# Linear attention with routed experts: closing the block without a GpSimd drain, preparing zT two steps ahead, and other PSUM banks for the last attention outputs

**Profiler page.** One profiled execution on the slowest core, in us unless ns is written; L12 is line 12 of the kernel. 1 busy time (PEld: TensorE's weight loads), 2 busy tenths in 40 slices (PEclk: granted clock), 3 DMA queues, 4 the chain that ended last, 5 costly groups with the idle time before them and its releaser, 6 DMA issues.

```text
span 178.2 us, 4632 instructions
## 1 busy us (share of the span) xinstructions
PE 141.5 (79%) x1106; PEld 129.9 (73%) x1106; DVE 114.7 (64%) x414; ACT 104.7 (59%) x332; POOL 102.0 (57%) x111
## 2 busy tenths in 40 slices
PE   0075697999895986985698979999999798999810
PEld 0065596989664865865697979999999788989710
DVE  4899748999756766875466545766676636645510
ACT  8488997994543464454464566776577544656500
POOL 7500002998672673663235627888788778887640
PEclk9999999999999999999999999999999999999995
DMA  5997000940087733442227865888888767744310
GB/s 143 340 302 335 7 0 5 342 144 4 15 240 212 218 108 89 104 104 78 76 79 201 251 197 134 156 162 168 178 163 163 158 144 143 124 37 44 35 39 0
DMA packets 18874, 24.24 MB, mean 136 GB/s; under 512 B 2625, under 2 KB 12993, under 8 KB 18721
## 3 DMA queue, kind: packets, MB, share of 16 engines
q1 hardware_dynamic: 13456, 19.50, 35.1%
q0 software_dynamic: 5392, 4.46, 18.3%
HBM read 17.59 MB, written 6.36 MB: 134 GB/s over the span
## 4 chain that ended last, share of the span: by engine, by line
PE 55%; DVE 19%; issue 7%; ACT 7%; another core or an unknown queue 4%; DVEq 2%; DMA 2%; POOLq 1%; POOL 1%; ACTq 0%
PE bank L632 20%; PE bank L644 19%; PE bank L592 4%; PE bank L602 3%; ACT xn L424 2%; PE bank L617 2%; PE bank L538 2%; PE bank L529 2%; DVE lane_neg L831 2%; DVE feat_q L907 2%; PE bank L624 2%; PE bank L610 2%; DMA x<-in_x 2%; DVE stats L694 1%
## 5 line engine op out<-in xcount | busy, mean ns | idle before, releaser
L493 ACT ACTIVATE hT<-bank,b 128x128 f32<-128x128 f32 x156 | 44.5, 369 | 35.4 <-PE bank L632 33.8
L365 POOL DMA_INDIRECT out<-rows,token_at x29 | 45.3, 1563 | 13.8 <-DVE rows L948 10.2
L350 POOL DMA_INDIRECT rows<-z_rows,token_at x32 | 30.4, 950 | 27.7 <-PE bank L632 12.9
L644 PE MATMUL bank<-w,hT 128*128 x312 | 43.3, 282 | 3.6 <-issue 2.0
L632 PE MATMUL bank<-zT,feat_k 128*128 128x128 f32 x312 | 42.6, 279 | 3.7 <-DVE zT L933 2.0
L632 PEld LDWEIGHTS bank<-zT,feat_k 128*128 128x128 f32 x312 | 37.8, 191 | 5.8 <-DVE zT L933 4.9
L644 PEld LDWEIGHTS bank<-w,hT 128*128 128x128 f32 x312 | 37.8, 191 | 5.4 <-issue 4.9
L381 POOL TENSOR_TENSOR feat_k<-feat_k,k_exp 128x256 f32<-128x256 f32 x16 | 14.4, 919 | 24.8 <-ACT k_exp L472 24.3
L933 DVE TENSOR_SCALAR zT<-xn,ln_g,ln_b 128x128 f32 x39 | 13.7, 352 | 9.0 <-issue 7.6
L948 DVE SCALAR_TENSOR_TENSOR rows<-y_own,weight,rows 128x128 f32 x39 | 13.7, 351 | 7.3 <-issue 4.3
L938 DVE TENSOR_TENSOR weight<-own,rows 128x1 f32<-128x1 f32 x39 | 6.4, 163 | 16.9 <-PE bank L644 11.4
(11 more groups left out here) (114 smaller groups left out, 236.3 us busy)
## 6 DMA issues: line engine op xcount, KB each, us to landing
feat_k<-in_w1T SPq DMA_DIRECT2D x39, 256.0 KB
z_rows<-xn SPq DMA_DIRECT2D x4, 528.0 KB, 5.8
w<-in_w2T SPq DMA_DIRECT2D x1, 2048.0 KB, 10.9
out<-x SPq DMA_DIRECT2D x8, 256.0 KB
x<-in_x SPq DMA_DIRECT2D x2, 768.0 KB, 7.3
x<-in_x SPq DMA_DIRECT2D x2, 256.0 KB, 2.9
b<-in_b SPq DMA_DIRECT2D x1, 512.0 KB, 6.3
rows<-z_rows,token_at POOLq DMA_INDIRECT x32
```

Source lines behind the costliest of these rows:

```text
L350: g.indirect_dma_start(out=rows[:, t, :], out_offset=None, in_=z_dram, in_offset=bass.IndirectOffsetOnAxis(ap=token_at[:, t:t + 1], axis=0 ...
L365: g.indirect_dma_start(out=out_rows, out_offset=bass.IndirectOffsetOnAxis(ap=token_at[:, t:t + 1], axis=0), in_=rows[:, t, 0:D], in_offset ...
L493: last = a.activation(hT[:, par, c * P:(c + 1) * P], bank[hidden_bank(s)][:, c * P:(c + 1) * P], ACT.Relu, bias=b1[:, c, bass.ds(e, 1)])
L644: last = t_.matmul(bank[y_bank(s)][:, 0:D], hT[:, par, c * P:(c + 1) * P], w2[:, bass.ds(e * (FC * D) + c * D, D)], start=(c == 0), stop=( ...
```

**Starting point.**

| | before |
|---|---|
| median of 3 runs (lowest to highest) | 180.81 us (180.78 to 182.89) |
| profiled execution, its time / its span | 179.98 us / 178.2 us |
| busy: PE, PE weight loads | 141.5 us (79%), 129.9 us (73%) |
| busy: DVE, ACT, POOL | 114.7 us (64%), 104.7 us (59%), 102.0 us (57%) |
| chain that ended last, by engine | PE 55%, DVE 19%, issue 7%, ACT 7% |
| chain, the two largest lines | PE L632 20% (`hidden`), PE L644 19% (`second`) |
| mean granted TensorE clock | 0.988 |

**Reference program.**

```python
xn = layernorm(x)
# attention, 16 heads of 8
q, k = elu(xn @ Wq.T) + 1, elu(xn @ Wk.T) + 1
v = xn @ Wv.T
kv = einsum('bnhd,bnhm->bhdm', k, v)
att = einsum('bnhd,bhdm->bnhm', q, kv) / (einsum('bnhd,bhd->bnh', q, k.sum(axis=1))[..., None] + 1e-6)
att = att.reshape(b, n, d) @ Wo.T
# experts: each token goes to the one of 8 whose centroid fits best
aff = xn @ centroids.T
e = argmax(aff, axis=1); alpha = sigmoid(aff[e])
h = relu(layernorm(xn, ln_g[e], ln_b[e]) @ w1[e].T + b1[e])        # 128 -> 512
ye = xn + h @ w2[e].T + b2[e]                                      # 512 -> 128
ffn = alpha * ye + (1 - alpha) * xn
out = x + att + ffn
```

**Modification.** Five things are changed. The block is made with `no_gpsimd_drain=True`. zT has three buffers instead of two; step s+2 is prepared in step s instead of step s+1, the first two are prepared ahead of the attention work of the last two batches, and VectorE loads its routing words one step earlier. The outputs of batches 13, 14 and 15 go to banks 1, 4 and 1, where it was 2, 1 and 4; batch 14 therefore waits for all heads, since bank 4 holds the last `num`. The second `hidden` group, which writes bank 2, waits for 12 residual adds instead of 14. On TensorE `num` stands ahead of `hidden` in the loop.

```diff
--- before.py
+++ after.py
@@ -49,6 +49,7 @@
     PER_WORD = 3
     TURN = 3
     LOOK = 3
+    ZT_RING = 3
     FFN_AT = NB
     G_TWO = (2, 5, 8, 11, 14)
     S_TWO = (3, 6)
@@ -153,7 +154,7 @@
         base_late = sb("base_late", [P, LATE, D])
         scaled = sb("scaled", [P, TURN, D])
         rowsT = xn
-        zT = sb("zT", [P, 2, P])
+        zT = sb("zT", [P, ZT_RING, P])
         hT = sb("hT", [P, 2, F])
         weight = sb("weight", [P, 2, 1])
         y_own = sb("y_own", [P, 2, D])
@@ -193,7 +194,7 @@
         turn_done, rowsT_ready, zt_ready, h_done, h_ready, y_done, y_own_ready, weight_ready, y_ready = (
             sem(n) for n in ("turn_done", "rowsT_ready", "zt_ready", "h_done", "h_ready", "y_done", "y_own_ready", "weight_ready", "y_ready"))
 
-        block = ctx.enter_context(nc.Block())
+        block = ctx.enter_context(nc.Block(no_gpsimd_drain=True))
 
         def chunk_of(t):
 
@@ -222,7 +223,7 @@
 
         def out_bank(b):
 
-            return bank[{NB - 2: 1, NB - 1: 4}.get(b, 2 if b % 2 else 6)]
+            return bank[{NB - 3: 1, NB - 2: 4, NB - 1: 1}.get(b, 2 if b % 2 else 6)]
 
         def w1_place(s):
 
@@ -613,6 +614,8 @@
             def out_project(b, par):
                 pe.wait_ge(ht_copied, b + 1)
                 wait_for(pe, base_ready, b - 1)
+                if b == NB - 2:
+                    pe.wait_ge(heads_ready, NB)
                 for j in range(TB):
                     mm = t_.matmul(out_bank(b)[:, j * D:(j + 1) * D], headsT[:, par, j * P:(j + 1) * P], wo[:, :],
                                    start=True, stop=True)
@@ -627,9 +630,9 @@
                 pe.wait_ge(zt_ready, s + 1)
                 pe.wait_ge(w1_in[s % W1_RING], 16 * (s // W1_RING + 1))
                 if s == 1:
-                    pe.wait_ge(base_ready, NB - 2)
+                    pe.wait_ge(base_ready, NB - 4)
                 for c in range(FC):
-                    last = t_.matmul(bank[hidden_bank(s)][:, c * P:(c + 1) * P], w1_now[:, s % W1_RING * FC + c, :], zT[:, par, :],
+                    last = t_.matmul(bank[hidden_bank(s)][:, c * P:(c + 1) * P], w1_now[:, s % W1_RING * FC + c, :], zT[:, s % ZT_RING, :],
                                      start=True, stop=True)
                 last.then_inc(h_done, 1)
 
@@ -669,10 +672,10 @@
                     project_q(j)
                 if 0 <= s + LOOK < NT:
                     turn_rows(s + LOOK)
+                if j - 1 < NB:
+                    num(j - 1, (j - 1) % 2)
                 if 0 <= s < NSTEP:
                     hidden(s, s % 2)
-                if j - 1 < NB:
-                    num(j - 1, (j - 1) % 2)
                 if 0 <= j - 2 < NB:
                     turn_heads(j - 2, j % 2)
                 if s >= 1:
@@ -926,11 +929,11 @@
                 two = x[:, b * TB:(b + 1) * TB, :]
                 v_.tensor_tensor(two, out_bank(b)[:, 0:TB * D].rearrange("p (j d) -> p j d", j=TB), two, ALU.add).then_inc(base_ready, 1)
 
-            def turned(s, par, e, tile):
+            def turned(s, e, tile):
 
                 dve.wait_ge(rowsT_ready, min(s + 1, NT))
-                wait_for(dve, h_done, s - 1)
-                v_.tensor_scalar(zT[:, par, :], one(rowsT, tile), ln_g[:, bass.ds(e, 1)], ln_b[:, bass.ds(e, 1)],
+                wait_for(dve, h_done, s - ZT_RING + 1)
+                v_.tensor_scalar(zT[:, s % ZT_RING, :], one(rowsT, tile), ln_g[:, bass.ds(e, 1)], ln_b[:, bass.ds(e, 1)],
                                  ALU.mult, ALU.add).then_inc(zt_ready, 1)
 
             def result(s, par, e, tile):
@@ -974,11 +977,13 @@
                 s = j - FFN_AT
                 if s >= 2:
                     result(s - 2, s % 2, steps.expert(s - 2), steps.tile(s - 2))
+                if -2 <= s < 0:
+                    turned(s + 2, steps.expert(s + 2), steps.tile(s + 2))
                 attention(j)
                 if s >= 2:
                     accumulate(s - 2, s % 2, steps.tile(s - 2))
-                if 0 <= s + 1 < NSTEP:
-                    turned(s + 1, (s + 1) % 2, steps.expert(s + 1), steps.tile(s + 1))
+                if 2 <= s + 2 < NSTEP:
+                    turned(s + 2, steps.expert(s + 2), steps.tile(s + 2))
                 if 0 <= s + LOOK + 2 < NT:
                     scale(s + LOOK + 2)
                 if 0 <= j - 3 < NB:
@@ -986,8 +991,8 @@
                 if s == NT - LATE:
                     for i in range(LATE):
                         add_base(i)
-                if 0 <= s + 2 < NSTEP:
-                    steps.word(s + 2)
+                if 0 <= s + 3 < NSTEP:
+                    steps.word(s + 3)
 
 
 def kernel(L0_attn_x, L0_attn_Wq, L0_attn_Wk, L0_attn_Wv, L0_attn_Wo, L0_ffn_centroids, L0_ffn_ln_g, L0_ffn_ln_b,
```

**Outcome.** New time over old: 0.9466, so faster.

| | before | changed |
|---|---|---|
| median of 10 runs (lowest to highest) | 181.69 us (180.19 to 182.89) | 171.55 us (171.20 to 174.78) |
| ratio to before, 95% interval | | 0.9466 (0.9418 to 0.9514) |
| profiled execution, its time / its span | 179.98 / 178.2 us | 171.08 / 169.4 us |

What follows compares the result with a forecast made beforehand. From about 90 us on TensorE was taken to bound the kernel, alternating two expert matmul groups; 2.6 - 0.2 + 0.8 + 2.5 = 5.7 us saved, 180.8 - 5.7 = 175.1 us, between 172.6 and 177.6.

Steps and rivals of the forecast that it cites:

- The hand-over: Attention to experts, 81 to 87 us: zT and residual-add gaps close, 1.12 + 1.50 = 2.6 us, less 0.2 for VectorE.
- the zT work that VectorE now does earlier: Two zT of 0.35 us before the last batches' feat_q and den; 0.2 us charged, as feat_q had 0.38 us idle.
- num ahead of hidden: At the hand-over, last num stood behind first hidden group though feat_q was ready at 81.27; credited within the 2.6 us.
- The later zT waits: Expert part after the hand-over: two steps of lead cover the other two zT waits, 0.9 us, counted as 0.8.
- The close of the block: After the last scatter SyncE waits 4.2 us; the drain's share estimated at 2.5 us, anywhere from 0.5 to 3.5.
- The waits for ScalarE's hT: TensorE's waits for hT in the expert part, 1.6 us, claimed to stay.
- GpSimd's scatters: Scatters run back to back at the later zT waits and may keep a little: 0.8 counted of 0.9 us.
- The way to a slower kernel: VectorE's last-batch chain lengthens beyond the gaps' gain, close costs as before: about 181.8 us; chance of slower 0.02.

**Why the direction was right and the gain was larger than forecast.**

The main cause of the measured gain is threefold. The drain at the close of the block: left out alone, it took the kernel before from 182.40 to 177.40 us (ratio 0.9758, 0.9696 to 0.9819), 3.9 us in the trace. The second step of lead of zT in the steady expert steps: taken back alone, it brought those 36 steps from 74.59 to 77.11 us, the 77.05 of before, and the ratio from 0.9466 to 0.9641 (0.9566 to 0.9716). The hand-over from attention to the experts: 8.26 us before, 5.76 after; of its parts only the banks and the place of num were taken back alone. Together 3.9 + 2.5 + 2.5 = 8.9 us, for a span that went from 178.2 to 169.4. The ratio gives 9.7 us, and 8.6 us when the changed kernel was measured again (0.9527, 0.9456 to 0.9599); what lies between that and the spans is within the scatter of the runs.

**The hand-over: right in size by luck, only partly in its reasons.** The prediction added two waits of TensorE, 1.12 us for zT and 1.50 us for the residual add, took off 0.2 for the zT work that VectorE now does earlier, and came to 2.4 us; 2.50 were measured. But the three changes that it credited are not alike. The banks, taken back alone, cost 0.8 us and not the 1.5 of the wait that they remove: with zT early that wait is 1.03 us, and without it TensorE's weight loads stand 0.26 us before turning the last heads and 0.15 us before the first `second` instead. And num ahead of hidden, counted as part of the gain, seems to cost time: with hidden in front again, the hand-over took 5.20 us where the changed kernel beside it took 5.77, one trace each and not resolved by the times. There hidden in front starts 0.60 us earlier, ScalarE's first hT 0.53 us earlier, and TensorE reaches what hangs on ScalarE sooner. In another trace of the same order the last feat_q came late and hidden ran ahead of it, where with num in front TensorE can stand: with the banks taken back it stood 0.97 us for feat_q. That leaves 2.50 - 0.8 + 0.6 = 2.3 us for the early zT, by subtraction and not by a run of its own, where the prediction had 1.12 for its wait and took 0.2 off. The sum came out because these errors cancel, which is luck.

**The later zT waits: the step that failed first, 0.8 us forecast, 2.5 measured.** The prediction saw TensorE alternate the two matmul groups with hardly a gap, and took what the lead could give from the waits of the matmuls, 2.0 us in three places, of which 1.1 belonged to the hand-over. The row of the weight loads, on the page of the kernel before, says more. Below it stand the weight loads of the second group in its timeline, and the waits of the weight loads from 89 us on, behind the hand-over:

```profile
L632 PE MATMUL bank<-zT,feat_k 128*128 128x128 f32 x312 | 42.6, 279 | 3.7 <-DVE zT L933 2.0
...
L632 PEld LDWEIGHTS bank<-zT,feat_k 128*128 128x128 f32 x312 | 37.8, 191 | 5.8 <-DVE zT L933 4.9
```

```profile
86.44 0.97 PEld L632 LDWEIGHTS bank<-zT,feat_k 128*128 128x128 f32 x8 [1.71 <-DVE zT L933]
```

```profile
PEld bank L632 <- DVE zT L933: 1.9, 5, 0.8
```

The 4.9 us that the weight loads' row puts down to zT must be read with care: 1.31 of it is the first group, and 1.71 is the second group, whose zT had been finished for 0.64 us (85.45 + 0.35) and which in truth waited for the residual add, as the matmul's own line says. Behind the hand-over 1.9 us are left, and 0.6 us more whose releaser the profile does not name; together 2.5 us, where the matmuls show 0.9 and 0.2. What is loaded there is w1 and not zT: the loads are held because the kernel's wait for zT stands ahead of the whole group. A weight load that is let go early starts 0.11 us ahead of its matmul and under the one before; one that is held starts with its matmul, the group of eight takes 1.16 us where it takes 1.06 otherwise, and the profile counts the difference as busy time. Busy plus idle of these matmuls was 42.6 + 3.7 = 46.3 us, and is 41.2 after: 5.1 us. With the lead taken back it was 44.1. Not all of such a difference is won: idle time ahead of the `second` matmuls went from 3.6 to 4.8 us, and was 2.8 with the lead taken back. The Trainium skill says in "TensorE: Matmul & The Clock Gate", Part 2, Step-by-step, that the loads of weights are pulled ahead of matmuls in flight while matmuls keep program order; the trace agrees, with loads starting 0.11 us before their matmuls when nothing holds them.

These holds are spread over the steady steps and are short. Before, the first load was held by zT in 11 of the 37 groups behind the hand-over, and in none after. The last eight steps, in which TensorE has no more rows to turn, gave most for their number: 16.1 us before, 15.9 with the lead taken back, 14.9 after. The longest single hold of zT, 0.62 us by the matmul's row, lies behind a pause of VectorE of 1.6 us that every trace has at its 28th step. There the lead gave no more than 0.6 us over six steps (14.4, 14.3 and 13.8 us), as `second` then waits 0.79 us, behind an hT that ScalarE makes only after the same pause (the profile names no releaser there).

**The close of the block: 2.5 us forecast, 3.9 measured.** The prediction read that SyncE waited 4.2 us at the close with all its data landed, and gave the drain 2.5 of it, "anywhere from 0.5 to 3.5", an estimate with no row behind it. The measured 3.9 us lie above that range. With the drain left out, 0.2 us of that wait stayed, in the kernel before as in the changed one: the meeting of the engines by semaphores costs next to nothing, and nearly all of the 4.2 us was the drain. What could have been read ahead of the result is that no engine had other work in those 4.2 us, so the whole of it was at stake.

**What else was said.** The waits for ScalarE's hT would stay: they did, 1.6 us before and after by name, and with those whose releaser is not named the idle time ahead of the `second` matmuls grew from 3.6 to 4.8 us. GpSimd's scatters would keep a little of the gain: between the last hidden group and the last scatter lie 5.32 us before and 5.43 after, 5.66 in the second trace of the changed kernel, so 0.1 to 0.3 us. The way to a slower kernel, VectorE's chain through the last batches growing longer, did not come about: the last feat_q started at 80.80 us, and at 80.85 before.

The range reached down to 172.6 us and the median came out at 171.55. The two mis-sized terms, the lead of zT in the steady steps and the drain, were 1.7 and 1.4 us too small, both in the same direction.

**What to carry to other kernels.**

Where an operand comes late, read the weight loads' row beside the matmuls': a held load lengthens the matmul group inside its busy time, and busy plus idle of the two kernels is what compares. Check the named releaser of a load against its matmul's, since the two can differ. A step of lead was worth more here (2.5 us) than the matmul waits that name the operand (0.9), since many short holds do not show as such waits; of a pause of the producer it covered only part, as another wait stood right behind it. Compare stretches whose ends lie outside what moved: the five steps from the 25th to the 30th `hidden` took 12.53 us before and 10.98 after, which looks like 1.5 us for the pause alone; but a wait had moved out of them into the next step, and with that step in it is 14.4 against 13.8. At the end of a kernel, time in which one engine waits for the others and none has work is at stake as a whole, not by a guessed share. And once the operand is early, an order that was chosen around its lateness should be looked at again.

**What the runs showed of the hardware that was not expected.**

- The close of a block with GpSimd's drain took 4.2 us after the last data had landed, and 0.2 us without it. What the drain does in that time no trace shows.
- VectorE pauses at the same step of every kernel, for 1.61 to 1.66 us, with a release that the profile gives as "remote"; ScalarE, idle for 0.34 to 1.32 us there, resumes 0.1 us ahead of it. The cause is open.
- A first weight load that a semaphore holds starts with its matmul instead of 0.11 us before it, and the group of eight takes 1.16 us instead of 1.06.
- From the base gathers on, GpSimd's scatters now follow each other with 0.30 us between them up to the end, where the last three waited 0.45 to 0.93 us for VectorE before. GpSimd has 18% of the chain that ended last. That a still faster TensorE would gain little behind it is an argument from this trace and was not tried.
